# Routed layer's tiles written out, row numbers copied between the second and third scatter, first tiles in another order

### What is the reference?

```python
x = x + layernorm(mamba_block(layernorm(x)))            # x: 4 x 2048 x 256
h = layernorm(x)
idx = argmax(pe @ sign(tile_sigs).T, axis=-1)           # 2048 positions, 8 experts
y_all = einsum('bsd,tod->bsto', h, W) + b
out = take_along_axis(y_all, idx)                       # expert idx[s] for position s
x = x + layernorm(out)
```

### What was edited?

The loop over tiles is gone on all four engines: the 23 tiles are written out with constant numbers. On GpSimd the copy of the row numbers for tile k + 5 stands between the second and third scatter of tile k, where it stood behind the fourth; a semaphore increment ahead of the scatters is gone. On ScalarE tile 0 is evacuated before tile 1 is normalized, where it was after. TensorE's transposes wait for each batch of the normalized tile, where they waited for all four; a product waits for the half of the output bank that it writes, where it waited for the whole tile; and the number of the expert is loaded ahead of each of the two products of a tile, where it was loaded once. VectorE's order of steps is the same.

```diff
-        scatter_due = sem("scatter_due")
...
-        def tiles(eng, body):
-            for k in range(GB):
-                body(k, 0, k, k, NTILE)
-            with eng.Fori(1, NTILE // GB) as i:
-                for j in range(GB):
-                    body(GB * i + j, i, j, NTILE, NTILE)
-            for k in range(NTILE // GB * GB, NTILE):
-                body(k, k // GB, k % GB, NTILE, NTILE - 1 - k)
 
...
-            def scatter(k, i):
-                pool.wait_ge(o_done, k + 1)
-                pool.sem_inc(scatter_due, 1)
-                for b in range(BATCH):
+            def scatter(k, i, batches):
+                for b in batches:
                     nc.gpsimd.indirect_dma_start(
                         out=out_rows, out_offset=bass.IndirectOffsetOnAxis(ap=row[i][:], axis=0),
                         in_=go[i % 3][:, DM * b:DM * (b + 1)], in_offset=None, element_offset=b * SEQ * DM,
@@ -667,15 +655,15 @@
             for k in range(GATHER_AHEAD):
                 gather(k, k)
 
-            def tile(k, turn_of, i, before, after):
-                if after >= GATHER_AHEAD:
-                    gather(k + GATHER_AHEAD, (i + GATHER_AHEAD) % GB)
-                scatter(k, i)
-                if after > GATHER_AHEAD:
-                    ahead = i + GATHER_AHEAD + 1
-                    set_row(k + GATHER_AHEAD + 1, turn_of + ahead // GB, ahead % GB)
-
-            tiles(pool, tile)
+            for k in range(NTILE):
+                if k + GATHER_AHEAD < NTILE:
+                    gather(k + GATHER_AHEAD, (k + GATHER_AHEAD) % GB)
+                pool.wait_ge(o_done, k + 1)
+                scatter(k, k % GB, range(0, 2))
+                ahead = k + GATHER_AHEAD + 1
+                if ahead < NTILE:
+                    set_row(ahead, ahead // GB, ahead % GB)
+                scatter(k, k % GB, range(2, BATCH))
 
...
             def g_root(k):
+                if k < 2:
+                    act.wait_ge(gathered[k], 16)
                 act.wait_ge(g_var, k + 1)
                 wait(act, g_rstd, k)
                 nc.scalar.activation(g_std[:], g_mv[:, :, 1], ACT.Sqrt).then_inc(g_rooted, 1)
 
-            def g_apply(k, i):
+            def g_apply(k):
+                i = k % GB
                 act.wait_ge(g_shifted, k + 1)
                 wait(act, g_turned, NM * (k - 1))
                 for b in range(BATCH):
                     nc.scalar.activation(gn[i % 2][:, b, :], gx[i][:, DM * b:DM * (b + 1)], ACT.Identity,
                                          bias=g_shift[:, b:b + 1], scale=g_rs[:, b:b + 1]).then_inc(g_normed, 1)
 
-            def g_evacuate(k, i):
+            def g_evacuate(k):
+                i = k % GB
                 for h in range(NM):
                     act.wait_ge(g_turned, NM * k + h + 1)
                     wait(act, g_mult, 2 * (k - 1))
@@ -842,7 +834,8 @@
                 wait(act, o_rstd, k)
                 nc.scalar.activation(o_std[:], o_mv[:, :, 1], ACT.Sqrt).then_inc(o_rooted, 1)
 
-            def o_apply(k, turn_of, i):
+            def o_apply(k):
+                turn_of, i = k // GB, k % GB
                 act.wait_ge(o_shifted, k + 1)
                 wait(act, scattered[(i - 3) % GB], 16 * BATCH * (turn_of + (i >= 3)))
                 for b in range(BATCH):
@@ -850,28 +843,17 @@
                                          po[i % 2][b // 2][:, DM * (b % 2):DM * (b % 2 + 1)], ACT.Identity,
                                          bias=o_shift[:, b:b + 1], scale=o_rs[:, b:b + 1]).then_inc(o_normed, 1)
 
-            act.wait_ge(gathered[0], 16)
-            g_root(0)
-            g_apply(0, 0)
-            act.wait_ge(gathered[1], 16)
-            g_root(1)
-            g_apply(1, 1)
-            g_evacuate(0, 0)
-
-            def tile(k, turn_of, i, before, after):
-                if before > 0:
+            for k in range(-2, NTILE + 1):
+                if 0 <= k - 1 < NTILE:
                     o_root(k - 1)
-                    o_apply(k - 1, turn_of - (i == 0), (i - 1) % GB)
-                if after > 1:
+                if 0 <= k - 1 < NTILE:
+                    o_apply(k - 1)
+                if 0 <= k + 2 < NTILE:
                     g_root(k + 2)
-                if after > 0:
-                    g_evacuate(k + 1, i + 1)
-                if after > 1:
-                    g_apply(k + 2, (i + 2) % GB)
-
-            tiles(act, tile)
-            o_root(NTILE - 1)
-            o_apply(NTILE - 1, (NTILE - 1) // GB, (NTILE - 1) % GB)
+                if 0 <= k + 1 < NTILE:
+                    g_evacuate(k + 1)
+                if 0 <= k + 2 < NTILE:
+                    g_apply(k + 2)
 
...
-            def transposes(k, i):
+            def transposes(k):
                 for h in range(NM):
-                    pe.wait_ge(g_normed, BATCH * (k + 1))
                     wait(pe, g_evac, NM * (k - 1) + h + 1)
                     for b in range(BATCH):
+                        if h == 0:
+                            pe.wait_ge(g_normed, BATCH * k + b + 1)
                         last = nc.tensor.transpose(y[h][:, P * b:P * (b + 1)],
-                                                   gn[i % 2][:, b, P * h:P * (h + 1)], eye[:])
+                                                   gn[k % 2][:, b, P * h:P * (h + 1)], eye[:])
                     last.then_inc(g_turned, 1)
 
-            transposes(0, 0)
-
-            def tile(k, turn_of, i, before, after):
-                e = pe.value_load(tile_exp[0:1, bass.ds(k, 1)], min_val=0, max_val=NE - 1)
-                pe.wait_ge(g_evac, NM * (k + 1))
-                wait(pe, o_normed, BATCH * (k - 1))
-                for pair in range(2):
-                    both = po[i % 2][pair][:, :].rearrange("p (b o) -> p b o", b=2)
-                    nc.tensor.matmul(both, ones_row, b_ffn[:, bass.ds(e, 1), :].broadcast_to([1, 2, DM]), start=True,
-                                     stop=False)
-                    for b in (2 * pair, 2 * pair + 1):
-                        for h in range(NM):
-                            last = nc.tensor.matmul(both[:, b % 2, :], gT[i % 2][:, h, P * b:P * (b + 1)],
-                                                    w_ffn[:, bass.ds(e, 1), h, :], start=False,
-                                                    stop=(b % 2 == 1 and h == NM - 1))
-                    last.then_inc(g_mult, 1)
-                    if pair == 0 and after > 0:
-                        transposes(k + 1, i + 1)
-
-            tiles(pe, tile)
+            def mult(k, pair):
+                both = po[k % 2][pair][:, :].rearrange("p (b o) -> p b o", b=2)
+                e = pe.value_load(tile_exp[0:1, k:k + 1], min_val=0, max_val=NE - 1)
+                if pair == 0:
+                    pe.wait_ge(g_evac, NM * (k + 1))
+                wait(pe, o_normed, BATCH * (k - 2) + 2 * pair + 2)
+                nc.tensor.matmul(both, ones_row, b_ffn[:, bass.ds(e, 1), :].broadcast_to([1, 2, DM]), start=True,
+                                 stop=False)
+                for b in (2 * pair, 2 * pair + 1):
+                    for h in range(NM):
+                        last = nc.tensor.matmul(both[:, b % 2, :], gT[k % 2][:, h, P * b:P * (b + 1)],
+                                                w_ffn[:, bass.ds(e, 1), h, :], start=False, stop=(b % 2 == 1 and h == NM - 1))
+                last.then_inc(g_mult, 1)
+
+            for k in range(-1, NTILE):
+                if 0 <= k < NTILE:
+                    mult(k, 0)
+                if 0 <= k + 1 < NTILE:
+                    transposes(k + 1)
+                if 0 <= k < NTILE:
+                    mult(k, 1)
 
...
-            for k in range(2):
-                g_stat(k, 0, k)
-                g_aggregate(k)
-                g_invert(k)
-
-            def tile(k, turn_of, i, before, after):
-                if before > 0:
+            for k in range(-2, NTILE + 1):
+                if 0 <= k - 1 < NTILE:
                     o_invert(k - 1)
-                if after > 1:
-                    g_stat(k + 2, turn_of + (i + 2) // GB, (i + 2) % GB)
+                if 0 <= k + 2 < NTILE:
+                    g_stat(k + 2)
+                if 0 <= k + 2 < NTILE:
                     g_aggregate(k + 2)
-                o_stat(k, i, 0)
-                o_stat(k, i, 1)
-                if after > 1:
+                if 0 <= k < NTILE:
+                    o_half(k, 0)
+                if 0 <= k + 2 < NTILE:
                     g_invert(k + 2)
-                if before > 0:
-                    add_x1(k - 1, (i - 1) % GB)
-                o_stat(k, i, 2)
-                o_stat(k, i, 3)
-                o_aggregate(k)
-
-            tiles(dve, tile)
-            o_invert(NTILE - 1)
-            add_x1(NTILE - 1, (NTILE - 1) % GB)
+                if 0 <= k - 1 < NTILE:
+                    add_x1(k - 1)
+                if 0 <= k < NTILE:
+                    o_half(k, 1)
+                if 0 <= k < NTILE:
+                    o_aggregate(k)
 
 
```

(38 more changed lines are left out.)

### What did one profiled run look like?

The page is one execution under the profiler, slowest core; times in us unless marked ns, Lnnn a source line. Parts: engine busy times, 40 slices in busy tenths (PEclk is TensorE's granted clock), DMA queues, the critical chain, the costliest instruction groups (busy, mean ns, idle before and its releaser), DMA issues. The chain is left out here.

```text
span 2002.7 us, 33722 instructions
## 1 busy us (share of the span) xinstructions
PE 1892.9 (95%) x11880; PEld 1443.3 (72%) x11881; DVE 1751.0 (87%) x2521; ACT 1761.5 (88%) x2880; POOL 1678.4 (84%) x945
## 2 busy tenths in 40 slices
PE   7889999999999999999999999999999998958996
PEld 4567778787777777777778787777777777745654
DVE  5888999999989999999999999989899998866675
ACT  2998999999999999999999999999999998846665
POOL 0598797989898998989898989898998989773766
PEclk9999999999999999999999999999999999988999
DMA  2111111121112111021212111211121110322231
GB/s 75 58 49 43 49 39 42 48 68 45 65 48 67 47 59 57 30 86 33 80 38 75 38 65 43 70 48 65 48 65 37 40 62 32 127 69 68 96 103 50
DMA packets 75844, 116.52 MB, mean 58 GB/s; under 512 B 12901, under 2 KB 38001, under 8 KB 75393
## 3 DMA queue, kind: packets, MB, share of 16 engines
q1 hardware_dynamic: 67442, 97.61, 15.6%
q0 software_dynamic: 8240, 16.81, 2.6%
HBM read 100.72 MB, written 20.99 MB: 61 GB/s over the span
## 5 line engine op out<-in xcount | busy, mean ns | idle before, releaser
L573 POOL TENSOR_TENSOR hb<-hb,cc 128x2048 f32<-128x2048 f32 x255 | 1161.1, 4556 | 57.6 <-DVE hb L1184 37.0
L1184 DVE TENSOR_TENSOR_SCAN hb<-dA,state,bx 128x512 f32<-128x512 f32 x768 | 946.8, 1265 | 68.4 <-PE bx L958 66.5
L734 ACT ACTIVATE dA<-dt,neg_a 128x512 f32<-128x512 f32 x1024 | 732.3, 715 | 40.7 <-DVE hb L1184 37.7
L746 ACT ACTIVATE v<-uT,bT 128x512 f32<-128x512 f32 x1020 | 726.5, 712 | 0.0
L958 PEld LDWEIGHTS bx<-params,v 128*128 128x128 f32 x4096 | 479.7, 141 | 291.3 <-issue 152.9
L958 PE MATMUL bx<-params,v 128*128 128x128 f32 x4096 | 622.1, 276 | 37.5 <-ACT v L746 20.2
L974 PE MATMUL y<-params,hb 128*128 128x128 f32 x4080 | 591.6, 274 | 7.7 <-POOL hb L573 7.6
L974 PEld LDWEIGHTS y<-params,hb 128*128 128x128 f32 x4080 | 475.6, 142 | 10.4 <-POOL hb L573 9.7
L1184 DVE TENSOR_TENSOR_SCAN hb<-dA,bx 128x512 f32<-128x512 f32 x256 | 301.2, 1207 | 39.0 <-PE bx L958 38.3
L907 PE MATMUL turn<-xr,conv_diag 128*128 128x512 f32 x384 | 187.0, 598 | 3.7 <-DVE xc L1139 3.7
L656 POOL DMA_INDIRECT out<-dt,row x92 | 92.4, 1005 | 59.9 <-DVE dt L1413 34.7
(11 more groups left out here) (171 smaller groups left out, 2118.5 us busy)
## 6 DMA issues: line engine op xcount, KB each, us to landing
cc<-c_scratch SPq DMA_DIRECT2D x256, 256.0 KB, 3.2
xf<-in_x SPq DMA_DIRECT2D x17, 512.0 KB, 3.6
xb<-in_x SPq DMA_DIRECT2D x15, 512.0 KB, 4.8
x_rows<-ob SPq DMA_DIRECT2D x15, 512.0 KB, 3.2
xc<-in_ffn_w SPq DMA_DIRECT2D x1, 2048.0 KB
out<-dt,row POOLq DMA_INDIRECT x92, 2.4
w_in<-in_in_w SPq DMA_DIRECT2D x1, 1024.0 KB, 6.9
w_out<-in_out_w SPq DMA_DIRECT2D x1, 512.0 KB, 5.6
```

The lines of the kernel that those rows point to most:

```text
L573: nc.gpsimd.tensor_tensor(hb[:, g % HB], hb[:, g % HB], cc[:, j % NCC:j % NCC + 1, :].broadcast_to([P, ND, T]), ALU.mult).then_inc(hc_done, 1)
L734: nc.scalar.activation(dA[:, unit % NDA, :], dt[c % 2][:, d, :], ACT.Exp, scale=neg_a[:, d, g:g + 1]).then_inc(da_done, 1)
L746: nc.scalar.activation(v[j % NV][:, m, :], uT[:, m, :], ACT.Copy, scale=bT[k % 2][:, m, s:s + 1]).then_inc(v_done, 1)
L1184: nc.vector.tensor_tensor_scan(hb[:, g % HB, n % ND, :], dA[:, unit % NDA, :], bx[unit % 2][:], state[:, n:n + 1] if c % PER else 0.0, ALU ...
```

### What were the times without the change?

| | |
|---|---|
| median of 3 runs | 2007.16 us (2005.51 to 2007.37) |
| profiled execution, its time | 2004.51 us |
| its span | 2002.7 us |
| busy: PE, DVE, ACT, POOL | 1892.9, 1751.0, 1761.5, 1678.4 us |
| first gather issued | at 1796.22 us |
| first scatter issued | at 1826.51 us |
| last scatter issued | at 1997.74 us |

### What did the forecast say?

The prediction took GpSimd's two-tile ring of 15.9 us to bound the routed stage. Terms of -4.5, -2, -1.5 and +0.5 us sum to -7.5, of which 6.7 counted: 2000.5 us expected, between 1996.5 and 2005.

### What happened to the run time?

New time over old: 0.993, so faster.

The changed kernel takes 1992.78 us (median of 4 runs, 1990.72 to 1995.98) against 2007.26 us before: a ratio of 0.993, 95% interval 0.9913 to 0.9947, 14.5 us less; the interval is 10.6 to 17.5 us. The forecast was 2000.5 us, with a range down to 1996.5.

A forecast was written before the change was run, and what follows sets the result against it.

The forecast's parts named there:

- A ring sets the pace, and TensorE has slack: Routed stage: gather, landing, VectorE's work, four scatters, next gather set GpSimd's pace, 15.9 us per two tiles; TensorE has some slack.
- The copy: GpSimd, routed stage: row-number copy between second and third scatter spares the gather's wait, 0.5 us per ring, nine rings: -4.5 us.
- copies that run long beside VectorE's addition: GpSimd, routed stage: some copies take 1.1 us beside VectorE's large addition; after the second scatter it is over: -2 us.
- The strongest counter-case: GpSimd ring: scatter behind the copy pays 0.8 us, copy waits for previous tile's scatters; 2009 us; slower given 0.03.
- The start of the stage: ScalarE evacuates tile 0 before normalizing tile 1, and its transposes start per batch: -1.5 us up to the first scatter.
- The half microsecond added for a second register load and written-out code: TensorE's second register load per tile and the written-out tiles add about +0.5 us where TensorE sets the end.

### Why was the prediction wrong: the removed increment was left out of the sum?

The gain of 14.5 us comes mainly from two edits on GpSimd, of which the forecast priced one: the copy of the row numbers in its new place is worth 5.3 us, the semaphore increment taken away ahead of the scatters 6.1 us. The forecast was 2000.5 us, from terms of 7.5 us of which it counted 6.7 without saying why the rest was taken off. Medians, each kernel with one more part of the change than the one above it, and its difference to that one (2006.6 is the kernel before as it ran beside most of these; beside the others it was 2006.0 and 2007.3):

| step | us | difference |
|---|---|---|
| kernel before | 2006.6 | |
| tiles written out | 2005.8 | -0.8, not resolved |
| copy between second and third scatter | 2000.5 | -5.3 |
| increment ahead of the scatters gone | 1994.4 | -6.1 |
| ScalarE and TensorE in the new order | 1992.8 | -1.6, not resolved |

- **A ring sets the pace, and TensorE has slack: it fits the kernel before and the copy, not the changed kernel.** The forecast took a gather, its landing, VectorE's work, four scatters and the next gather as the ring, 15.9 us for two tiles. Moving the copy back into it makes the changed kernel fall behind steadily, tile by tile, 7.8 us by tile 17. With both edits the ring takes 14.9 us on the mean, and over stretches of 20 us TensorE is busy without a break: little slack is left.
- **The copy: right in mechanism and nearly in size.** The gather was to begin 1.3 us after the last scatter's start instead of 2.0; it begins 1.28 us after it. The forecast counted 4.5 us for this and 2 us for copies that run long beside VectorE's addition, 6.5 together. Moved alone, the copy gave 5.3 us, with the increment gone 8.8 us. The long copies did go, from 8.0 to 4.6 us for all 23, but the gathers now start earlier and meet that addition themselves: all 23 took 27.1 us before and 31.0 us after.
- **The strongest counter-case, a scatter that pays 0.8 us behind the copy: wrong.** It starts 0.16 us after the copy's end, as it waits for nothing.
- **The increment: the step that failed.** The forecast took no term for the semaphore increment that goes away between the wait for VectorE's addition and a tile's first scatter. With it a waiting scatter starts 0.81 us after the addition ends, without it 0.27 us. Put back alone into the changed kernel it costs 5.2 us (1997.97 against 1992.78 us), and added to the kernel with the old order on ScalarE and TensorE 6.1 us (2000.45 against 1994.37 us). With this term, 7.5 + 5 to 6 us comes to 12.5 to 13.5 us, against 14.5 measured. The trace of the kernel before held the distance: 0.81 us from an addition's end to the scatter, beside 0.30 us between two scatters with no wait. It didn't hold the 5 to 6 us. Nine turns of the ring at 0.54 us make 4.9 us, but that this is close is chance: in both pairs of profiles the increment costs next to nothing between tiles 6 and 15 and 3.6 us after the last gather (33.05 against 29.44 us, 33.01 against 29.45), where with it TensorE waits longer for the products of tile 18 (2.20 us against none, 1.89 us against 0.88) and then runs at a lower clock (0.86 and 0.83 of full speed over 20 us, against 1.00 in both kernels without it).
- **The start of the stage: the forecast said 1.5 us.** First gather to first scatter fell by 2.5 us in the profile, 0.6 of it the shorter wait of that scatter (0.88 to 0.28 us after the addition). With ScalarE and TensorE put back to the old order it is 2.7 us longer than in the changed kernel, but by the last tile 1.2 us of that is left in the profiles: more than half of it is given back on the way. In the medians the new order is worth 1.6 us, which the runs don't resolve from none.
- **The half microsecond added for a second register load and written-out code: not seen.** The tail is as long with one load per tile as with two (29.45 and 29.44 us), and writing the tiles out made no difference (ratio 0.9998, 0.9989 to 1.0008).

The two edits on GpSimd aren't simply added. With the increment gone the copy's move is worth 8.8 us (2001.56 against 1992.78), with it in place and ScalarE and TensorE in the old order 5.3 us. In the profiles both pairs agree up to tile 15 (7.5 and 7.8 us) and part in the last tiles (7.4 and 3.9 us at the last): there the kernel with the moved copy and the increment has the long wait and the lower clock of TensorE, and the changed kernel doesn't. With the copy behind the fourth scatter, in turn, taking the increment away brought nothing between gathers 5 and 22 (134.6 us, against 134.3 with the tiles written out and the increment in place): the waits for VectorE are shorter than in the kernel before (4.45 us instead of 8.62), but the gathers, more of which began beside VectorE's addition, took 2.8 us longer. These are one profile of each kernel. That an increment costs 5 to 6 us by way of TensorE's late wait is read from them; no run holds TensorE's clock fixed to show it alone.

Nor is the gain the whole of what GpSimd saved. From the gather of tile 5 to that of tile 22 the idle time in front of its instructions, waits for VectorE left out, fell from 32.5 to 20.7 us and the copies from 6.1 to 3.7 us, 14.2 us in all; the gathers gave back 3.7 us and the waits for VectorE 1.9 us, and the stretch got 8.8 us shorter (sums over the timelines, whose rows overlap by some tenths). A new floor has come near. In the stretch from 1866 to 1886 us TensorE is busy for 20.00 of 20 us at a granted clock of 1.00, at 6.8 us a tile, so 22 more tiles behind the first can't be done in less than 150 us in this form. Where it waits for 1.5 us, as at 1898, the next eight products take 3.56 us instead of 1.99, with the mean granted clock of that stretch at 0.91: part of it at the lower level of 1.2 GHz.

### What carries over to other kernels?

Read the distance from the end of what is waited for to the start of what waits, and compare it with the same instruction where nothing is waited for: an increment that stands between a wait and a DMA on GpSimd cost 0.54 us here each time there was something to wait for, and a diff that deletes one deserves a term of its own. What such a delay is worth in the end is a second question: here it was lost or found where it made another engine wait, and 0.54 us times the turns gave the right size for the wrong reason. Give an instruction that waits for its own engine's result something else to follow first: the copy two scatters earlier took a 0.8 us wait off the path (of which the increment ahead of the gather was 0.55 us) for 0.1 us in its new place. When two edits act on the same ring, expect the next limit soon, here TensorE at 6.8 us a tile against a ring that had come down to 7.4.

### What did the runs show of the hardware that was not expected?

A semaphore increment of its own between a satisfied wait and an indirect DMA on GpSimd delays the DMA by 0.54 us, whether another engine is waited for (0.81 against 0.27 us) or GpSimd's own copy (0.82 against 0.27 us). All 45 waiting scatters of four kernels with it start 0.81 to 0.89 us after the addition, all 50 of four kernels without it 0.27 or 0.28 us. Where nothing has to be waited for it shows nothing: the changed kernel's gathers still have their increment and start 0.30 us behind the last scatter, like scatters without one. The trace shows when the DMA starts, not why.

A gather that begins while VectorE adds two tiles from SBUF takes longer. The timeline after, VectorE and GpSimd:

```profile
1904.18 1.22 DVE L1403 TENSOR_TENSOR dt<-dt,hb 128x1024 f32<-128x1024 f32 x1
...
1904.64 1.67 POOL L637 DMA_INDIRECT hb<-x_rows,row  x1 [0.30 <-issue]
...
1911.86 1.04 POOL L637 DMA_INDIRECT hb<-x_rows,row  x1 [0.30 <-issue]
```

The gather at 1904.64 ends 0.91 us after the addition, having taken 1.67 us; the one at 1911.86, which began before an addition (1912.48) and was under way by then, takes 1.04 us. In this trace all nine gathers that begin 0.04 to 0.76 us into an addition end 0.91 or 0.92 us after it; the longest took 2.1 us. The Trainium skill, SBUF — State Buffer, section Who interferes with whom, says that a VectorE instruction with two SBUF inputs contends with a GpSimd instruction that reads SBUF. The trace of the kernel before agrees for the copy of the row numbers: the five that began during an addition ended 0.03 to 0.05 us after it, and took up to 1.24 us instead of 0.2. The trace after shows the same lengthening for the issue of an indirect DMA.
